# One tanh for each slot of coefficients, in a decoder layer on eight cores

## The edit

Each of the five slots gets its own projection: five matmuls with 32 columns of A each, which write side by side into 32 partitions of one PSUM bank (5 x 52 columns), and one tanh over 32 x 260 that reads them with the order swapped. The slots stand in the order decay, key, receptance, gate, value (before: decay, receptance, key, value, gate), and TensorE's instructions are put in a new order, with the projections of receptance, gate and value between later products. Some PSUM banks are others.

```diff
-ORDER = (0, 3, 1, 2, 4)
-W_, R_, K_, V_, G_ = range(NS)
+ORDER = (0, 1, 3, 4, 2)
+W_, K_, R_, G_, V_ = range(NS)
-PROJECTED = [(0, 1), (1, 3), (3, NS)]
...
-        MIU = [bank[b][:, 0:S] for b in (0, 1, 7, 5, 0)]
-        MIXED = (W_, R_, K_, G_, V_)
-        HB = (7, 4, 2)
+        HB = (3, 4, 1, 3, 5)
+        MIU = [bank[b][:, 0:S] for b in (0, 0, 1, 3, 5)]
...
-            def tanh_of(q):
-                s0, s1 = PROJECTED[q]
-                n = (s1 - s0) * SRC
-                act.wait_ge(h_pe, q + 1)
-                for i in range(NS):
-                    src = bank[HB[q]][i * LR:(i + 1) * LR, 0:n] if i < P // LR else bank[HB[q]][0:LR, S:S + n]
-                    last = a.activation(hT[:, s0:s1, :].rearrange("m s (t i) -> m (s t) i", i=NS)[:, :, i], src, ACT.Tanh)
-                last.then_inc(h_done, 1)
-
-            tanh_of(0)
-            tanh_of(1)
-            tanh_of(2)
-            act.wait_ge(w1_pe, 1)
-            a.activation(w1[:], bank[3][0:TDR, 0:S], ACT.Tanh).then_inc(w1_done, 1)
-
+            for p in range(NS):
+                act.wait_ge(h_pe, p + 1)
+                a.activation(hT[:, p, :].rearrange("m (t i) -> m t i", i=NS),
+                             bank[HB[p]][0:LR, 0:NS * SRC].rearrange("m (i t) -> m t i", i=NS), ACT.Tanh).then_inc(h_done, 1)
+                if p == K_:
+                    act.wait_ge(w1_pe, 1)
+                    a.activation(w1[:], bank[2][0:TDR, 0:S], ACT.Tanh).then_inc(w1_done, 1)
...
             mix_in(W_)
-            for p in (R_, K_):
+            for p in (K_, R_):
                 mix_in(p)
...
-            def coefficients(q):
-                s0, s1 = PROJECTED[q]
-                pe.wait_ge(xx_done, s1 // 2 + 1)
-                n = (s1 - s0) * SRC
-                b = bank[HB[q]]
-                t.matmul(b[:, 0:n], A[:, 0:P], xx[:, s0 * SRC:s1 * SRC], start=True, stop=True)
-                t.matmul(b[0:LR, S:S + n], A[:, P:GR], xx[:, s0 * SRC:s1 * SRC], start=True, stop=True).then_inc(h_pe, 1)
-
-            coefficients(0)
+            def coefficients(p):
+
+                pe.wait_ge(xx_done, p // 2 + 1)
+                for i in range(NS):
+                    last = t.matmul(bank[HB[p]][0:LR, i * SRC:(i + 1) * SRC], A[:, i * LR:(i + 1) * LR],
+                                    xx[:, p * SRC:(p + 1) * SRC], start=True, stop=True)
+                last.then_inc(h_pe, 1)
+
+            def miu(p):
+                pe.wait_ge(h_done, p + 1)
+                t.matmul(MIU[p], bp[:, p, :], hT[:, p, bass.ds(turns[p], S)], start=True, stop=True).then_inc(miu_pe, 1)
+
+            coefficients(W_)
             pe.wait_ge(ln_xn, LN_X)
             for k in range(NK):
                 last = t.transpose(bank[6][:, tile(k)], xn[:, LN_OWN + k, :], ident)
             last.then_inc(own_pe, 1)
-            coefficients(1)
-            coefficients(2)
-
-            def miu(p):
-                t.matmul(MIU[p], bp[:, p, :], hT[:, p, bass.ds(turns[p], S)], start=True, stop=True).then_inc(miu_pe, 1)
-
+            coefficients(K_)
             pe.wait_ge(d_bp, 16)
-            pe.wait_ge(h_done, 1)
             miu(W_)
             pe.wait_ge(own_done, 1)
             pe.wait_ge(d_proj, 16)
-            t.matmul(bank[3][0:TDR, 0:S], W["tdA"], xT[:, 1:], start=True, stop=False)
-            pe.wait_ge(h_done, 2)
+            pe.wait_ge(mixT_done, MT)
+            pe.wait_ge(xx_done, MT)
+            t.matmul(bank[2][0:TDR, 0:S], W["tdA"], xT[:, 1:], start=True, stop=False)
+            coefficients(R_)
+            pe.wait_ge(mixed_done, W_ + 1)
+            t.matmul(bank[2][0:TDR, 0:S], W["tdA"], mixed[:, W_], start=False, stop=True).then_inc(w1_pe, 1)
+            miu(K_)
+            coefficients(G_)
+            coefficients(V_)
+            pe.wait_ge(w1_done, 1)
+            t.matmul(bank[2][:, S:2 * S], W["tdB"][0:TDR], w1[:], start=True, stop=True).then_inc(w2_pe, 1)
             miu(R_)
-            pe.wait_ge(mixed_done, W_ + 1)
-            t.matmul(bank[3][0:TDR, 0:S], W["tdA"], mixed[:, W_], start=False, stop=True).then_inc(w1_pe, 1)
-            miu(K_)
-            pe.wait_ge(h_done, 3)
+            pe.wait_ge(x5_dve, 1)
+            t.matmul(bank[6][:, 0:S], W["WkT"], x5[:, K_], start=True, stop=True).then_inc(k_pe, 1)
             miu(G_)
-            pe.wait_ge(w1_done, 1)
-            t.matmul(bank[3][:, S:2 * S], W["tdB"][0:TDR], w1[:], start=True, stop=True).then_inc(w2_pe, 1)
-            pe.wait_ge(x5_dve, 1)
+            pe.wait_ge(x5_dve, 2)
             t.matmul(bank[4][:, 0:S], W["WrT"], x5[:, R_], start=True, stop=True).then_inc(r_pe, 1)
-            pe.wait_ge(x5_dve, 2)
-            t.matmul(bank[6][:, 0:S], W["WkT"], x5[:, K_], start=True, stop=True).then_inc(k_pe, 1)
             miu(V_)
```

More of the change, by code:

```diff
@@ L409, in _ @@
             act.wait_ge(w2_pe, 1)
-            a.activation(dec[:], bank[3][:, S:2 * S], ACT.Exp, bias=col["td_miu"]).then_inc(dec_done, 1)
+            a.activation(dec[:], bank[2][:, S:2 * S], ACT.Exp, bias=col["td_miu"]).then_inc(dec_done, 1)
             act.wait_ge(r_pe, 1)
@@ L571, in mix_input @@
                 per_slot = lambda ap: ap.rearrange("p (s q) -> p s q", s=n)
-                v.scalar_tensor_tensor(per_slot(xx[:, slots[0] * SRC:(slots[-1] + 1) * SRC]), per_slot(bank[3 + k][:, 0:n * SRC]),
+                v.scalar_tensor_tensor(per_slot(xx[:, slots[0] * SRC:(slots[-1] + 1) * SRC]), per_slot(bank[k][:, P:P + n * SRC]),
                                        col["miu_x"], per_slot(xmT[:, k, 0:n * ROWS])[:, :, 1:], ALU.mult, ALU.add).then_inc(xx_done, 1)
@@ L588, in mix_in @@
             def mix_in(p):
-                dve.wait_ge(miu_pe, MIXED.index(p) + 1)
+                dve.wait_ge(miu_pe, p + 1)
                 v.scalar_tensor_tensor(mixed[:, p], MIU[p], col[f"lam{ORDER[p]}"], dx[:], ALU.add, ALU.mult).then_inc(mixed_done, 1)
             mix_in(W_)
-            for p in (R_, K_):
+            for p in (K_, R_):
                 mix_in(p)
@@ L608, in _ @@
             v.tensor_tensor(by_head(WvTc[:]), by_head(W["WvT"]), bc(wv_mean[:, 1, :], [C, NH, HD]), ALU.subtract).then_inc(wv_step, 1)
-            dve.wait_ge(mixed_done, MIXED.index(G_) + 1)
+            dve.wait_ge(mixed_done, G_ + 1)
             v.tensor_tensor(x5[:, G_], mixed[:, G_], xT[:, 1:], ALU.add).then_inc(x5_dve, 1)
@@ L922, in _ @@
                 c = slice(slots[0] * SRC, (slots[-1] + 1) * SRC)
-                t.matmul(bank[3 + k][:, 0:len(slots) * SRC], xn[:, LN_MIX + k, :], shift[:, c], start=True, stop=True).then_inc(mix_pe, 1)
-            def coefficients(q):
-                s0, s1 = PROJECTED[q]
-                pe.wait_ge(xx_done, s1 // 2 + 1)
-                n = (s1 - s0) * SRC
-                b = bank[HB[q]]
-                t.matmul(b[:, 0:n], A[:, 0:P], xx[:, s0 * SRC:s1 * SRC], start=True, stop=True)
-                t.matmul(b[0:LR, S:S + n], A[:, P:GR], xx[:, s0 * SRC:s1 * SRC], start=True, stop=True).then_inc(h_pe, 1)
-            coefficients(0)
+                t.matmul(bank[k][:, P:P + len(slots) * SRC], xn[:, LN_MIX + k, :], shift[:, c], start=True, stop=True).then_inc(mix_pe, 1)
+            def coefficients(p):
[8 more added lines that the diff above has]
+            coefficients(W_)
             pe.wait_ge(ln_xn, LN_X)
```

## What the kernel has to compute

```python
x_last = jnp.concatenate([jnp.zeros_like(x[:, :1]), x[:, :-1]], axis=1)
b_a = x_last - x
xx = x + b_a * miu_x
h = jnp.tanh(xx @ A).reshape(5, B * T, 32)          # A: 128 x 160
miu = jnp.einsum('smk,skc->smc', h, Bp).reshape(5, B, T, C) + lam
x5 = x[None] + b_a[None] * miu
w_in, k_in, v_in, r_in, g_in = (x5[0], x5[1], x5[2], x5[3], x5[4])
w = td_miu + jnp.tanh(w_in @ tdA) @ tdB
k = k_in @ Wk.T * jnp.exp(jnp.minimum(w, 0.0))
v = v_in @ Wv.T
r = r_in @ Wr.T
g = jnp.tanh(g_in @ Wg1) @ Wg2
y = wkv6(r, k, v, w, u)
```

## Baseline

| what | value |
|---|---|
| measured time | 76.32 us median of 3 runs (76.18 to 76.38) |
| span of the profiled execution, slowest core (core 7) | 74.4 us |
| spans of the eight cores | 69.4 to 74.4 us |
| core 7, mean granted clock | 0.862 |
| core 6, span and mean granted clock | 69.4 us, 0.926 |
| TensorE busy, matmul | 66.8 us (90%), x384 |
| TensorE busy, weight load | 50.6 us (68%), x384 |
| VectorE busy | 47.5 us (64%), x178 |
| ScalarE busy | 35.3 us (47%), x105 |
| GpSimd busy | 27.6 us (37%), x56 |

### Its profile

The page is one execution under the profiler, slowest core; times in us unless marked ns, Lnnn a source line. Parts: engine busy times, 40 slices in busy tenths (PEclk is TensorE's granted clock), DMA queues, the critical chain, the costliest instruction groups (busy, mean ns, idle before and its releaser), DMA issues.

```text
span 74.4 us, 1293 instructions; the slowest of 8 cores (69.4 to 74.4 us)
## 1 busy us (share of the span) xinstructions
PE 66.8 (90%) x384; PEld 50.6 (68%) x384; DVE 47.5 (64%) x178; ACT 35.3 (47%) x105; POOL 27.6 (37%) x56
## 2 busy tenths in 40 slices
PE   4951999999999999999999689869999999999960
PEld 2311866326556967959765289449999999999940
DVE  0056850243615996882997974845999999576970
ACT  6000368806242677165346778012964294856300
POOL 4650300000004765872699985581000003347000
PEclk9999555555555559999999999999999999999999
DMA  0997999999920000000000000000000000000002
GB/s 4 213 175 261 279 316 286 335 347 327 352 117 0 0 0 4 0 9 9 0 0 0 0 0 0 0 0 9 0 0 0 0 0 4 9 0 0 0 0 71
DMA packets 2231, 5.81 MB, mean 78 GB/s; under 512 B 272, under 2 KB 912, under 8 KB 2224
## 3 DMA queue, kind: packets, MB, share of 16 engines
q1 hardware_dynamic: 2192, 5.73, 25.5%
q0 software_dynamic: 32, 0.00, 0.0%
HBM read 5.60 MB, written 0.13 MB: 77 GB/s over the span
## 4 chain that ended last, share of the span: by engine, by line
PE 77%; DVE 9%; DMA 6%; POOL 2%; issue 1%; SPq 1%; DVEq 0%
PE ps L1144 11%; PE ps L978 8%; PE ps L942 7%; DMA xnat<-in_x 6%; PE ps L1134 5%; PE ps L1133 5%; PE ps L1132 5%; PE ps L1102 3%; PE ps L1084 3%; PE ps L930 2%; DVE nmax L693 2%; DVE xn L541 2%; PE ps L931 2%; PE ps L960 2%; PE ps L958 2%; POOL rstd L325 2%
## 5 line engine op out<-in xcount | busy, mean ns | idle before, releaser
L355 POOL TENSOR_TENSOR wl<-wffn,wh 128x256 fp32r<-128x256 f32 x15 | 10.5, 728 | 1.2 <-ACT wh L428 1.2
L1144 PE MATMUL ps<-wffn,aa 128*128 128x128 f32 x72 | 10.5, 276 | 0.0
L1132 PE MATMUL ps<-xfh,wh 128*128 128x256 f32 x30 | 9.6, 319 | 0.0
L1144 PEld LDWEIGHTS ps<-wffn,aa 128*128 128x128 f32 x72 | 9.3, 192 | 0.2 <-DVE aa L855 0.2
L504 ACT ACTIVATE sg<-ps 128x256 f32<-128x256 f32 x16 | 5.9, 384 | 7.1 <-PE ps L1134 7.0
L1134 PE MATMUL ps<-xfh,wl 128*128 128x256 f32 x30 | 8.5, 285 | 0.0
L1133 PE MATMUL ps<-xfl,wh 128*128 128x256 f32 x30 | 8.5, 282 | 0.0
L855 DVE TENSOR_TENSOR aa<-sg,ps 128x256 f32<-128x256 f32 (+1 forms) x17 | 6.7, 399 | 1.4 <-PE ps L1144 0.7
L341 POOL TENSOR_TENSOR tot<-tot 128x128 f32<-128x128 f32 (+5 forms) x6 | 1.8, 296 | 14.5 <-DVE kq L606 14.5
L908 PE MATMUL ps<-junk 128*128 128x512 bf16 x19 | 6.2, 478 | 0.9 <-DVE junk L544 0.9
L871 DVE SCALAR_TENSOR_TENSOR xtok<-ps,r_tw,xtok 128x128 f32<-128x128 f32 x20 | 6.0, 344 | 0.8 <-PE ps L1144 0.8
(11 more groups left out here) (191 smaller groups left out, 134.1 us busy)
## 6 DMA issues: line engine op xcount, KB each, us to landing
wffn<-in_wffn SPq DMA_DIRECT2D x6, 576.0 KB, 11.7
proj<-in_proj SPq DMA_DIRECT2D x1, 497.0 KB, 6.6
post<-in_post SPq DMA_DIRECT2D x1, 416.0 KB, 7.5
early<-in_early SPq DMA_DIRECT2D x1, 279.0 KB, 4.6
ctxT<-in_ctxT SPq DMA_DIRECT2D x1, 256.0 KB, 7.9
xmix<-in_x_mix SPq DMA_DIRECT2D x1, 192.0 KB, 2.8
ints<-in_ints SPq DMA_DIRECT2D x1, 162.0 KB, 6.8
xnat<-in_x SPq DMA_DIRECT2D x1, 128.0 KB, 4.6
```

What stands on the lines that cost most here:

```text
L355: g.tensor_tensor(wl[:, e - WHOLE], wffn[:, e, 0:2 * C], wh[:, e - WHOLE].bitcast(F32), ALU.subtract).then_inc(wl_done, 1)
L1132: t.matmul(dst, hi, xfh[:], start=True, stop=False)
L1144: last = t.matmul(y_at(e, h), aa[:, e % DEPTH, tile(h)], wffn[:, e, 2 * C:3 * C], start=e <= E, stop=e != E)
```

## Measured

The edit cost 3.5% of the run time.

The changed kernel takes 78.99 us (median of five, 78.6 to 79.49) against 76.38 us (76.18 to 76.81): 2.6 us slower, a ratio of 1.0347 with a 95% interval of 1.0258 to 1.0436. Each ratio in this document compares the executions in which neither half of the chip lagged behind the other, so it can differ a little from the quotient of the two medians beside it.

What follows compares the result with a forecast made beforehand. The prediction took TensorE at 1.2 GHz to bound the coefficient stage: 76.3 us plus 3.4 us for the small projections, less a little for an earlier clock return, gives 79.4 us, within 76.6 to 81.8.

Steps and rivals of the forecast that it cites:

- That TensorE bounds the stage: Mixing-coefficient stage: on the slowest core the waits are on TensorE without a gap, 9.04 to near 23 us, at 1.2 GHz.
- the value product covers the copy of receptance: Behind the receptance product in the new order: the value product still hides ScalarE's copy of receptance; no size given.
- The extra work of the projections: Projections on TensorE: 25 small matmuls at 0.25 us, 6.2 us, replace pairs taking 2.80 us, a loss of 3.4 us.
- That the new order costs nothing: TensorE's product order: key before receptance and decay's second product later win nothing, as TensorE has no idle time; no cost counted.
- The "little" taken off: Whole kernel: a small unsized deduction from 76.3 + 3.4 us, for a clock that comes back relatively earlier.
- the way to the other side: TensorE's clock: denser small matmuls restore 2.4 GHz within the stage, returning some 4 us, kernel 75.6 us; chance of faster 0.10.

## Looking back

### Why the time came out near the prediction, and what it had wrong

**The main cause.** The kernel became 2.6 us slower because in every execution at least one of the eight cores ran the whole coefficient stage at TensorE's 1.2 GHz level, and such a core pays 2.7 us more than before: from the first projection to the first matmul of the recurrence (the first level product) 16.79 us in place of 14.10. One execution was profiled; that the other four had such cores is read from spans of 75.3 us and more. Of this 2.1 us are the projections, 25 matmuls of 32 rows by 52 columns in 4.90 us in place of three wide pairs in 2.80 us; the other 0.59 us are the order of the products, which costs 0.56 us when it is changed with the wide projections kept. The other cores are not the reason: thirty of forty spans were 67.6 to 71.8 us, below the 72.7 to 74.4 us that seven of eight cores had before.

**That TensorE bounds the stage: right on the slowest core, not on all.** The chain of the slowest core is TensorE's own products, one behind the other, before and after. The five tanh in place of fifteen took nothing off the end there. On cores at 2.4 GHz other engines are in the chain. Before, ten tanh, 2.87 us, stood in that of the one core that entered the stage at full clock. After, they are gone, but receptance comes last, and on a core at full clock the chain from 16.51 to 21.49 us is ScalarE's copies of it and VectorE's work behind them, with 0.48 us of TensorE. The forecast that the value product covers the copy of receptance held on the slowest core, but not there.

**The extra work of the projections: right in sign, too large.** The forecast took 0.25 us for a small matmul, 6.2 us for 25 and a loss of 3.4 us, between bounds of 0.18 and 0.31 us each. A slot of five takes 1.01 us at 1.2 GHz, 0.20 us each, and the loss is 2.1 us. The one small matmul of the old trace, 0.31 us, stood behind one with 128 weight columns; in a row they come close to the lower bound.

**That the new order costs nothing: wrong.** The forecast saw no price in the order. With the wide projections kept, the new order still made the way to the first level product 0.56 us longer and the kernel took 77.75 us against 76.32. In the rows of this stage a product took 0.85 us straight behind one whose weights have the same rows and columns, its weight load running under the other's matmul, and 1.15 us behind one of another shape, where the load waited some 0.65 us. The key product gained 0.30 us from its place behind receptance, and the two products from `hT` for key and gate, 2.00 us together, another 0.30. The changed order parts both pairs. The error here and the one above had opposite signs, 1.3 us too much and 0.6 too little. The "little" taken off for a clock that comes back relatively earlier did not show: on the slowest core it came back 5.2 us behind the first level product both before and after.

**The near hit was in part luck.** The two errors above nearly cancel, which puts 79.4 us so near 78.99. And the forecast took every core to stay at 1.2 GHz, where by the spans only 10 of 40 did; the sum fitted because in each of the five executions at least one was left. Without the core left behind, the profiled execution would have ended with its next slowest span, 71.8 us in place of 77.2, and so near 73.6 us (an estimate from these spans).

**The clock: named as the way to the other side, with the wrong condition.** The forecast said that denser small matmuls might bring 2.4 GHz back and the kernel to 75.6 us. By their spans 30 of 40 cores had it for much of the stage; in the profiled execution five of these had fallen to 1.2 GHz and came back within the stage, and two never left 2.4. Before, 21 of 112 spans were that short. What it left out is that the metric is the slowest of eight cores, so that a gain on seven is worth nothing while one stays behind. How much lay there was measured by four edits. With all twenty later small matmuls in a row ahead of the products, and nothing else moved, the changed kernel took 73.16 us, and no core stayed behind, though two fell to 1.2 GHz again at the first level products. With the small projections put into the old kernel's order, again in a row, the kernel took 71.93 us. With ten more dummy matmuls while the tokens are fetched, the changed kernel took 71.0 us with every core within 68.2 to 69.6 us. With five dummy matmuls, 2.25 us at 1.2 GHz, behind the old wide projections, most cores gained and one or two stayed behind, 77.9 us. So the small matmuls cost time wherever they stand, 2.1 us at 1.2 GHz and 0.80 us at 2.4 (2.53 us in place of 1.73, on cores at full clock with and without them), but in a row they give back more through the clock: split into runs of 5, 5, 5 and 10 between slower products they left a core at 1.2 GHz in each of five executions, joined and set ahead of the products in none of ten. The price in the forecast, 75.6 us, was too small a gain: with no core left behind it took 71.0 to 73.2 us.

**A busy TensorE did not bring the clock back before.** Between 12.4 and 19.0 us TensorE was busy for 6.60 of 6.60 us in the kernel before (core 7), with the granted clock at 0.50 all along. The Trainium skill, page "TensorE: Matmul & The Clock Gate", section "What's actually happening", says that the throttled state is the default and that activity lifts it. By that rule a stage as busy as this should have left 1.2 GHz; on core 7 it did not for some 20 us, from 8 to 28 us, so here a full busy share in the profile did not foretell the clock. In the run of 20 small matmuls the clock came back, and there the trace agrees with the page. What distinguishes the two in the traces is that the sparse products come at 1.15 us each with a weight load that waits for them ("issue" ahead of the load), while small matmuls in a row come at 0.10 us per instruction without such a gap; that this difference is the cause was not tried alone.

**What stays open.** Which core is left behind in an execution of the changed kernel could not be told from its trace: cores 0 and 4 began their projections at 9.15 and 9.05 us; core 0 stayed at 1.2 GHz to the end of the stage, core 4 left it near 16 us, and core 3, the last to begin (9.91 us), left it near 11. And whether the changed kernel or the old one is faster once both have the ten dummies, 71.0 against 72.42 us, is inside their intervals.

### What to carry to other kernels

On several cores read the spans and TensorE's level of every core before summing durations: a change can make seven cores faster and the kernel slower. When a stage runs at 1.2 GHz although TensorE looks busy, first keep TensorE occupied through the wait ahead of it, and put small independent matmuls in a row in front of the products that depend on others, not between them. Price a small matmul by its neighbours in a row, and a product by whether the one before it has weights of the same rows and columns. And look at a core of either level: what bounds the stage at 1.2 GHz need not bound it at 2.4.

### What the runs showed of the hardware

Ten dummy matmuls in a wait at the start, work that computes nothing, took the kernel before from 76.32 to 72.42 us and the changed one to 71.0 us. A float32 matmul of 52 columns in a row of five took 0.20 us at 1.2 GHz and 0.115 us at 2.4 (1.01 and 0.57-0.58 us for five), less than a factor of two. And a recorded granted clock of 1.00 from the start of a trace was seen on cores whose products took the 1.15 us of the 1.2 GHz level, before the change (core 3) and after it (core 0). A float32 product of 256 columns behind one with weights of the same rows and columns took 0.85 us at 1.2 GHz, behind one of another shape 1.15; the two shapes were not exchanged in a run of their own.
